# Edge rows carry a column of ones, and each group of edges is loaded by four DMAs instead of one

## The chip, the cores and the metric

The kernel runs on one core of a Trainium2 chip. The metric is the device time of one execution in microseconds (us); lower is better. The engines are TensorE (PE in the rows; PEld is its weight load), VectorE (DVE), ScalarE (ACT), GpSimd (POOL) and SyncE (SP), which here only issues DMAs.

## What is computed

A graph with 6,250 nodes and 100,000 edges, 128 features, fp32, two layers. `dst` is sorted.

```python
h = maximum(layernorm(x), 0)
deg = segment_sum(ones, dst);  iso = deg == 0
for Wn, Ws, Wi in two layers:
    msg = (h[src] + edge_attr) @ Wn.T
    agg = segment_sum(msg, dst) / maximum(deg, 1)[:, None]
    h = agg + where(iso, h @ Wi.T, h @ Ws.T)
    h = where(h >= 0, h, SLOPE * h)
out = x + h
```

The kernel sums rows before it multiplies by `Wn`: for each node the sum of `h[src]`, the sum of `edge_attr` rows and the degree. The sums over edge rows and the degrees are the same in both layers and are computed in layer 0 alone.

## The kernel before

**Edges.** They are cut into 66 groups of 1536 (`GROUPS`, the last one short). A group is 4 units (`QUADS`) of 384 edges; in a unit, partition p holds 3 edges (`SLOTS`) that follow each other in memory, 1536 bytes. As `dst` is sorted, the edges of a unit touch at most 32 nodes (`U`), those of a group at most 160 (`WIN`). If some input breaks this, a flag sends all engines into a general path, which the measured input doesn't take.

**Events.** Each group is an event. For it VectorE builds `unit_hot` (line 1217), fp32 one-hot matrices of 128 edges by 32 nodes, 12 in all, and `place` (line 1224), which puts the 4 x 32 unit nodes into 160 columns. TensorE sums the edge rows of the group (`event_sums`, side 'E', line 1499): 12 products of a one-hot matrix (stationary, 32 columns) with 128 columns of edge rows, four units side by side in the array, three slots accumulated. They go to columns 0 to 127 of `p_u`. Then come three products (line 1507) of all 128 one-hot columns, read as bf16 (`unit_ones`, the upper halves of the fp32 values), with a single column of ones; they give the degree part in column 128. For groups that aren't treated densely, side 'H' does the same 12 products with gathered rows of `h`, into columns 129 to 256. ScalarE copies `p_u` to `u_sb` (line 921), `event_place` (lines 1524, 1525, 1527) multiplies by `place`, and VectorE adds to the block sums `acc` and `acc_d` (lines 1234, 1237). In layer 0 events are 'E' (edge side alone, 34 groups) or 'B' (both, 32), in layer 1 'H'.

**Dense part.** For the other groups the sum of `h[src]` is a product with a matrix of edge counts. Per chunk of 128 edges VectorE builds one-hot tables (lines 1172, 1177, 1182; four per batch of four chunks), TensorE multiplies them (`chunk`, line 1486), VectorE adds the result to `packed` (line 1204), ScalarE unpacks it (line 938), and TensorE multiplies it with `h` split into three bf16 parts (line 1552).

**Blocks.** There are 25 blocks of 256 nodes. When all edge events of a block are added in layer 0, `degree_columns` (line 1534) turns the degrees from a row of `acc_d` (one partition) into two columns of `p_deg`, by two fp32 products with one partition of weights and one moving column; VectorE makes `rdeg`, `met` and `iso` of them. SP stores the block's edge sums to memory (`store_sums`, line 699), VectorE clears them (lines 1251, 1252), and SP loads them back for the block's turn (`e_in`, line 676). The rest of a block's work is `turn_rows` (1559), `weigh` (1564, 1565), ScalarE's copies (955, 961) and VectorE's `rows_out` (1280 to 1304).

**Order.** A planner (`make_plan`) deals all of this out over ticks, one chunk per tick, with costs of its own for each piece. Each engine runs its part of each tick in a fixed order and waits on semaphores. A count product waits for the addition of two chunks before (`k_add`). SP's queue is in that order as well: `load_edges(m + 3)` is issued at the tick in which event m's sums are copied and waits for `e_u` of event m; three buffers `edge[0..2]` rotate. Behind it in a tick stand `store_sums`, `load_block_sums`, `load_counts`, `load_block_rows` (668), `store_counts` (706) and `store_block` (691). The first three groups are loaded right after `s_tables`, which VectorE signals at the end of its set-up (line 1155).

Of the kernel before, what the change touches and what calls it, by code (L numbers as in the profile page):

```python
# [6 lines left out]
def gnn_program(nc, x, src, dst, edge_attr, Wn0, Ws0, Wi0, Wn1, Ws1, Wi1, out):  # L7
# [315 lines left out]
    edge_full = edge_attr[0:FULL * GROUP, :].rearrange("(s j p k) d -> p s j (k d)", j=QUADS, p=P, k=SLOTS)  # L323
    edge_tail = edge_attr[FULL * GROUP:EDGES, :].rearrange("(p k) d -> p (k d)", k=2)
# [6 lines left out]
    with ctx:  # L331
# [3 lines left out]
        def sem(name):  # L335
# [20 lines left out]
        rows_space = sb("rows_space", [P, 6 * CHUNKS * D])  # L356
        gath = [rows_space[:, i * CHUNKS * D:(i + 1) * CHUNKS * D].rearrange("p (q d) -> p q d", d=D) for i in range(3)]
        edge = [rows_space[:, (3 + i) * CHUNKS * D:(4 + i) * CHUNKS * D].rearrange("p (q d) -> p q d", d=D)
                for i in range(3)]
# [9 lines left out]
        def step_parts(layer, part, k):  # L369
# [40 lines left out]
        unit_ones = [hot_space[:, hots_w + i * UNIT_W:hots_w + (i + 1) * UNIT_W].bitcast(bf16).rearrange(  # L410
            "p (k w t) -> p k w t", k=SLOTS, t=2)[:, :, :, 1] for i in range(3)]
# [7 lines left out]
        ones_b = sb("ones_b", [P, 2], bf16)  # L419
# [13 lines left out]
        x_idx = sb("x_idx", [P, CHUNKS], i32)  # L433
# [8 lines left out]
        s_tbad = sb("s_tbad", [1, 8])  # L442
        s_gap = as_rows(hT)[0:GROUPS, 80:104]
        s_bad = sb("s_bad", [GROUPS, 8])
        s_worst = sb("s_worst", [GROUPS, 1])
# [121 lines left out]
        for h, n in enumerate(H_ORDER):  # L567
            s = (plan0.events[n] if n < plan1.event0 else plan1.events[n - plan1.event0])[1]
            gath_counts[h % 3] += 16 * (CHUNKS if s < FULL else 2)
            gath_total.append(gath_counts[h % 3])  # L570
        FIRST_H1 = sum(kind == 'B' for kind, _ in plan0.events)
# [45 lines left out]
        def _(sp):  # L617
# [24 lines left out]
            def load_edges(m):  # L642
# [4 lines left out]
                if s < FULL:  # L647
                    sp.dma_start(to[:, :, :].rearrange("p (j k) d -> p j (k d)", k=SLOTS), edge_full[:, s, :, :]
                                 ).then_inc(e_edge[m % 3], 16)
                else:  # L650
                    sp.dma_start(to[0:TAIL_P, 0:2, :].rearrange("p k d -> p (k d)"), edge_tail).then_inc(e_edge[m % 3], 16)
# [121 lines left out]
            with sp.If(mixed_sp != 0):  # L773
                with sp.Fori(0, FULL) as s:
                    sp.wait_ge(x_win, s * TILES + 1)
                    mark(sp)
                    sp.dma_start(edge[0][:, :, :].rearrange("p (s j k) d -> p s j (k d)", s=1, k=SLOTS),
                                 edge_full[:, ds(s, 1), :, :]).then_inc(x_edge, 16)
                sp.wait_ge(x_win, FULL * TILES + 1)
                sp.dma_start(edge[0][0:TAIL_P, 0:2, :].rearrange("p k d -> p (k d)"), edge_tail).then_inc(x_edge, 16)  # L780
# [228 lines left out]
        def _(dve):  # L1009
# [141 lines left out]
            dve.tensor_scalar(val_tab[:, :], t_tile, 1.0, None, ALU.add)  # L1151
# [508 lines left out]
```

## Time and profile before

| | us |
|---|---|
| median of 3 runs | 1115.08 (1112.7 to 1115.78) |
| the profiled execution | 1116.51 |
| its span in the profile | 1114.0 |
| TensorE busy (matmuls) | 940.0 (84%) |
| VectorE busy | 666.0 (60%) |
| GpSimd busy | 651.1 (58%) |
| ScalarE busy | 533.1 (48%) |
| mean granted TensorE clock | 0.93 |
| DMA traffic | 185.39 MB |

Busy times are of instructions on the engine; DMA issues and waits don't count. Shares are of the span. A granted clock of 1.00 is 2.4 GHz, 0.50 is 1.2 GHz. An fp32 product appears as two records. The durations of TensorE's records contain the way through the array, so back to back they overlap; what a product costs in a stream is read from start to start.

### The profile page before, as it was taken

What the parts mean: (1) busy time and instruction counts of PE and PEld (TensorE: products, weight loads), DVE (VectorE), ACT (ScalarE), POOL (GpSimd) and SP (SyncE); (2) the same over time, 40 slices, a digit from 0 to 9 for tenths busy, and PEclk for the clock granted to TensorE, in tenths of its full rate; (3) what the DMA queues carried; (4) which work ended last, traced back from release to release, by engine and by line L of the source; (5) the groups of instructions that cost most, each with busy time, mean ns of one, the idle gap of its engine ahead of it and who ended that gap; (6) DMA issues with size and microseconds to landing.
All of it is one profiled execution on the core that took longest, in us unless ns stands there. A gap on an engine that the chain in (4) does not pass through costs nothing. (4 is left out here: it accounts for less than half of the span.)

```text
span 1114.0 us, 26015 instructions
## 1 busy us (share of the span) xinstructions
PE 940.0 (84%) x9038; PEld 720.5 (65%) x9038; DVE 666.0 (60%) x2148; ACT 533.1 (48%) x535; POOL 651.1 (58%) x652
## 2 busy tenths in 40 slices
PE   2137888898888999979989898397999999999995
PEld 1114666576565766657767576275778888888883
DVE  5988676776767767777867877557522222221224
ACT  6811524254242461525533550872376667666641
POOL 2078777775756556766775000677777776576610
PEclk9996888899989999979999999689899999999997
DMA  6354757766576675777776421322266868576511
GB/s 165 111 162 134 243 173 222 205 221 200 161 213 198 191 225 176 235 207 215 209 217 182 148 86 34 113 61 72 62 175 169 241 170 239 168 208 200 164 51 33
DMA packets 160758, 185.39 MB, mean 166 GB/s; under 512 B 15874, under 2 KB 137202, under 8 KB 160628
## 3 DMA queue, kind: packets, MB, share of 16 engines
q1 hardware_dynamic: 136942, 138.52, 41.2%
q0 software_dynamic: 20480, 41.98, 13.6%
q10 hardware_dynamic: 3206, 3.20, 1.0%
q8 instruction: 75, 1.23, 0.5%
q14 instruction: 55, 0.45, 0.1%
HBM read 143.88 MB, written 39.77 MB: 165 GB/s over the span
## 5 line engine op out<-in xcount | busy, mean ns | idle before, releaser
L823 POOL DMA_INDIRECT rows_space<-h_rows,idx x640 | 643.6, 1006 | 413.1 <-issue 185.7
L1552 PE MATMUL p_all<-x_space,space 128*128 128x256 bf16 x4500 | 581.2, 279 | 21.4 <-ACT x_space L938 13.3
L1552 PEld LDWEIGHTS p_all<-x_space,space 128*128 128x128 bf16 x4500 | 451.6, 101 | 116.7 <-issue 16.9
L938 ACT ACTIVATE x_space<-space 128x2176 bf16<-128x2176 uint8 x180 | 349.7, 1976 | 44.8 <-PE p_all L1552 26.4
L1204 DVE TENSOR_TENSOR space<-space,p_all 128x238 f32 x516 | 203.9, 395 | 167.9 <-PE p_all L1486 121.2
L1486 PE MATMUL p_all<-hot_space 128*128 128x238 bf16 x516 | 191.7, 375 | 99.4 <-DVE space L1204 52.9
L921 ACT ACTIVATE u_sb<-p_all 128x257 f32<-128x257 f32 (+2 forms) x89 | 28.3, 318 | 293.6 <-PE p_all L1499 149.4
L1486 PEld LDWEIGHTS p_all<-hot_space 128*128 128x128 bf16 x516 | 58.6, 114 | 139.6 <-issue 74.3
L1499 PE MATMUL p_all<-rows_space,hot_space 128*32 128x128 f32 x2844 | 116.7, 300 | 1.1 <-issue 1.0
L1280 DVE SCALAR_TENSOR_TENSOR y<-p_all,met,mean 128x128 f32<-128x128 f32 x100 | 30.3, 344 | 140.7 <-ACT mean L961 140.5
L1499 PEld LDWEIGHTS p_all<-rows_space,hot_space 128*32 128x32 f32 x2844 | 79.5, 118 | 34.2 <-issue 32.5
L1177 DVE TENSOR_TENSOR hot_space<-iota_code,code_tab 128x476 bf16<-128x476 bf16 x258 | 100.3, 389 | 0.0
L1234 DVE TENSOR_TENSOR acc<-acc,p_all 128x160 f32<-128x160 f32 (+6 forms) x132 | 38.2, 297 | 80.9 <-PE p_all L1527 80.8
L961 ACT ACTIVATE mean<-p_all,rdeg 128x128 f32<-128x128 f32 x100 | 31.1, 362 | 83.5 <-PE p_all L1565 74.2
L955 ACT ACTIVATE hT<-p_all 128x256 f32<-128x256 f32 x50 | 19.1, 382 | 108.3 <-PE p_all L1559 99.4
L1565 PE MATMUL p_all<-wsT,hT 128*128 128x256 f32 x200 | 65.3, 411 | 0.0
L949 ACT ACTIVATE space<-space 128x2176 int32<-128x2176 int32 x29 | 57.0, 2012 | 0.5
L1172 DVE TENSOR_TENSOR hot_space<-iota_lane,lane_tab 128x512 bf16<-128x512 bf16 x129 | 53.2, 412 | 1.8 <-issue 1.8
L1182 DVE TENSOR_TENSOR hot_space<-hot_space,val_tab 128x512 bf16<-128x512 bf16 x129 | 53.0, 411 | 0.0
L1217 DVE TENSOR_TENSOR hot_space<-iota,rel 128x384 f32<-128x384 f32 x89 | 48.5, 545 | 0.0
L1564 PE MATMUL p_all<-wnT,agg 128*128 128x128 f32 x200 | 43.6, 302 | 2.4 <-ACT hT L955 2.4
L1564 PEld LDWEIGHTS p_all<-wnT,agg 128*128 128x128 f32 x200 | 34.1, 208 | 6.9 <-ACT hT L955 3.6
(145 smaller groups left out, 590.6 us busy)
## 6 DMA issues: line engine op xcount, KB each, us to landing
rows_space<-in_edge_attr SPq DMA_DIRECT2D x65, 768.0 KB
count_units<-space SPq DMA_DIRECT2D x24, 1088.0 KB, 9.7
space<-count_units SPq DMA_DIRECT2D x24, 1088.0 KB
rows_space<-h_rows,idx POOLq DMA_INDIRECT x640
h_in<-h_rows SPq DMA_DIRECT2D x50, 128.0 KB
e_in<-e_sums SPq DMA_DIRECT2D x50, 128.0 KB
h_rows<-x_space SPq DMA_DIRECT2D x5, 640.0 KB, 3.3
e_sums<-acc SPq DMA_DIRECT2D x25, 128.0 KB, 2.9
```

The costliest lines, as they stand in the source:

```text
L823: pool.indirect_dma_start(out=to[:, q, :], out_offset=None, in_=h_dram[layer][:, :], in_offset=bass.IndirectOffsetOnAxis(ap=idx[:, s, q:q ...
L938: act.activation(piece_sb[:, n % PIECES, 0:g, half * UNIT_C:(half + 1) * UNIT_C], packed_u8[:, 0:g, at:at + UNIT_C, r], ACT.Copy).then_inc ...
L949: act.activation(packed[:, :, at:at + UNIT_C], packed[:, :, at:at + UNIT_C], ACT.Copy, scale=0.0).then_inc(k_clear, 1)
L1172: dve.tensor_tensor(lane_hot[i][:, :, :], iota_lane[:, :, :], lane_tab[:, c:c + HB].unsqueeze(1).broadcast_to([P, P, HB]), ALU.is_equal).t ...
L1177: dve.tensor_tensor(code_hot[i][:, at, :], iota_code[:, at, :], code_tab[:, c:c + HB].unsqueeze(1).broadcast_to([P, CODES // 2, HB]), ALU. ...
L1182: dve.tensor_tensor(lane_hot[i][:, :, :], lane_hot[i][:, :, :], val_tab[:, c:c + HB].unsqueeze(1).broadcast_to([P, P, HB]), ALU.mult).then ...
L1204: dve.tensor_tensor(into, into, p_cnt[i % 2].rearrange("p (g w) -> p g w", w=CW), ALU.add).then_inc(k_add, 1)
L1486: nc.tensor.matmul(p_cnt[c % 2], lane_hot[i][:, :, k], code_hot[i][:, :, k], start=True, stop=True).then_inc(k_cnt, 1)
L1499: ins = nc.tensor.matmul(p_u[U * j:U * j + U, at:at + D], unit_hot[i][:, k, j, :], table[:, SLOTS * j + k, :], start=(k == 0), stop=(k == ...
L1552: ins = nc.tensor.matmul(p_prod[mg % 2], h_parts[:, part, GT * r + g, :], piece_sb[:, n % PIECES, g, :], start=(r == 0 and i == 0), stop=( ...
L1564: nc.tensor.matmul(p_blk[j][:, 0:D], pairs[:, :, j], wnT[:, layer, :], start=True, stop=True)
L1565: ins = nc.tensor.matmul(p_blk[j][:, D:3 * D], hT[:, j, :], wsT[:, layer, :], start=True, stop=True)
```

## The change

The edge buffers `edge[i]` get rows of 129 elements (`EDGE_W`) instead of 128. Element 128 of each row is set to 1.0 once, by VectorE, after the set-up has done with the space (three strided fills; one more chained wait). The edge sums take 129 columns, so that column 128 of `p_u` comes with them, and the three products of line 1507 with `unit_ones` are gone. As the rows in SBUF are no longer back to back, a group is loaded by four DMAs, one per unit, each of 128 partitions x 3 runs of 512 bytes in SBUF; the semaphore counts are summed up accordingly (`edge_total`). `degree_columns` reads the upper halves of `acc_d` as bf16 and multiplies with a bf16 one. Small tiles (`x_idx`, `s_tbad`, `s_bad`, `s_worst`) are laid over others to make room. The parts of the diff left out do the same in the general path.

```diff
@@ -320,8 +320,8 @@
     def folds_before(chunk):
         return sum(fold_after(m) <= chunk for m in FOLDS)
 
-    edge_full = edge_attr[0:FULL * GROUP, :].rearrange("(s j p k) d -> p s j (k d)", j=QUADS, p=P, k=SLOTS)
-    edge_tail = edge_attr[FULL * GROUP:EDGES, :].rearrange("(p k) d -> p (k d)", k=2)
+    edge_full = edge_attr[0:FULL * GROUP, :].rearrange("(s j p k) d -> p s j k d", j=QUADS, p=P, k=SLOTS)
+    edge_tail = edge_attr[FULL * GROUP:EDGES, :].rearrange("(p k) d -> p k d", k=2)
     x_full = x[0:(BLOCKS - 1) * BLOCK, :].rearrange("(b p j) d -> p b (j d)", p=P, j=2)
     x_tail = x[(BLOCKS - 1) * BLOCK:NODES, :].rearrange("(p j) d -> p (j d)", j=2)
     out_full = out[0:(BLOCKS - 1) * BLOCK, :].rearrange("(b p j) d -> p b (j d)", p=P, j=2)
@@ -353,10 +353,12 @@
         piece_sb = x_space[:, :].bitcast(bf16).rearrange("p (i g w) -> p i g w", i=PIECES, g=GT)
         x_hot = x_space[:, 0:CHUNKS * P].rearrange("p (q w) -> p q w", w=P)
 
-        rows_space = sb("rows_space", [P, 6 * CHUNKS * D])
+
+        EDGE_W = D + 1
+        rows_space = sb("rows_space", [P, 3 * CHUNKS * D + 3 * CHUNKS * EDGE_W])
         gath = [rows_space[:, i * CHUNKS * D:(i + 1) * CHUNKS * D].rearrange("p (q d) -> p q d", d=D) for i in range(3)]
-        edge = [rows_space[:, (3 + i) * CHUNKS * D:(4 + i) * CHUNKS * D].rearrange("p (q d) -> p q d", d=D)
-                for i in range(3)]
+        edge = [rows_space[:, 3 * CHUNKS * D + i * CHUNKS * EDGE_W:3 * CHUNKS * D + (i + 1) * CHUNKS * EDGE_W].rearrange(
+            "p (q d) -> p q d", d=EDGE_W) for i in range(3)]
         STEP_W = NB * 2 * D
         h1_sb = [rows_space[:, 3 * CHUNKS * D + i * STEP_W:3 * CHUNKS * D + (i + 1) * STEP_W] for i in range(3)]
 
@@ -407,8 +409,6 @@
         s_lo = hot_space[0:1, 0:LO].rearrange("o (q s) -> o q s", q=CHUNKS)
         s_loi = hot_space[0:1, LO:2 * LO].bitcast(i32)
         s_off = hot_space[0:1, 2 * LO:3 * LO].bitcast(i32)
-        unit_ones = [hot_space[:, hots_w + i * UNIT_W:hots_w + (i + 1) * UNIT_W].bitcast(bf16).rearrange(
-            "p (k w t) -> p k w t", k=SLOTS, t=2)[:, :, :, 1] for i in range(3)]
         place = [sb(f"place{i}", [P, WIN]) for i in range(3)]
         place_b = [place[i][:, :].bitcast(bf16).rearrange("p (w t) -> p w t", t=2)[:, :, 1] for i in range(3)]
         u_sb = [sb(f"u_sb{i}", [P, 2 * D + 1]) for i in range(2)]
@@ -416,7 +416,7 @@
         acc = sb("acc", [P, 5, 2, BLOCK])
         acc_d = sb("acc_d", [1, 5, BLOCK])
         ones = sb("ones", [P, P])
-        ones_b = sb("ones_b", [P, 2], bf16)
+        ones_b = sb("ones_b", [1, 2], bf16)
         ident = sb("ident", [P, P])
         wnT = sb("wnT", [P, 2, D])
         wsT = sb("wsT", [P, 2, 2 * D])
@@ -430,7 +430,7 @@
         agg = [sb(f"agg{i}", [P, BLOCK]) for i in range(2)]
         mean = sb("mean", [P, 2, D])
         y = [sb(f"y{i}", [P, 2, D]) for i in range(2)]
-        x_idx = sb("x_idx", [P, CHUNKS], i32)
+        x_idx = hot_space[:, hots_w:hots_w + CHUNKS].bitcast(i32)
 
         def as_rows(buffer):
             return buffer[:, :, :].rearrange("p j d -> p (j d)")
@@ -439,10 +439,10 @@
         s_tail_i = agg[0][0:1, 0:TAIL_E].bitcast(i32)
         s_tail = agg[1][0:1, 0:TAIL_E]
         s_tgap = [as_rows(y[i])[0:1, 0:TAIL_E] for i in range(2)]
-        s_tbad = sb("s_tbad", [1, 8])
+        s_tbad = place[0][0:1, 0:8]
         s_gap = as_rows(hT)[0:GROUPS, 80:104]
-        s_bad = sb("s_bad", [GROUPS, 8])
-        s_worst = sb("s_worst", [GROUPS, 1])
+        s_bad = place[1][0:GROUPS, 0:8]
+        s_worst = place[1][0:GROUPS, 16:17]
         s_start = sb("s_start", [GROUPS, 1])
         s_val = mean[0:GROUPS, 0, :].rearrange("s (j r) -> s j r", r=U)
         s_all = as_rows(hT)[0:1, 0:GROUPS + 8]
@@ -568,6 +568,10 @@
             s = (plan0.events[n] if n < plan1.event0 else plan1.events[n - plan1.event0])[1]
             gath_counts[h % 3] += 16 * (CHUNKS if s < FULL else 2)
             gath_total.append(gath_counts[h % 3])
+        edge_total, edge_counts = [], [0, 0, 0]
+        for n, (_, s) in enumerate(plan0.events):
+            edge_counts[n % 3] += 16 * (QUADS if s < FULL else 1)
+            edge_total.append(edge_counts[n % 3])
         FIRST_H1 = sum(kind == 'B' for kind, _ in plan0.events)
 
         def acc_slot(layer, b, s):
@@ -645,10 +649,11 @@
                 s = plan0.events[m][1]
                 to = edge[m % 3]
                 if s < FULL:
-                    sp.dma_start(to[:, :, :].rearrange("p (j k) d -> p j (k d)", k=SLOTS), edge_full[:, s, :, :]
-                                 ).then_inc(e_edge[m % 3], 16)
+                    for j in range(QUADS):
+                        sp.dma_start(to[:, SLOTS * j:SLOTS * j + SLOTS, 0:D], edge_full[:, s, j, :, :]
+                                     ).then_inc(e_edge[m % 3], 16)
                 else:
-                    sp.dma_start(to[0:TAIL_P, 0:2, :].rearrange("p k d -> p (k d)"), edge_tail).then_inc(e_edge[m % 3], 16)
+                    sp.dma_start(to[0:TAIL_P, 0:2, 0:D], edge_tail).then_inc(e_edge[m % 3], 16)
 
             def load_step(k):
 
...
@@ -1148,9 +1155,11 @@
 
             link(dve.tensor_scalar(t_tile, t_r, 32512.5, -32257.5, ALU.mult, ALU.add))
             link(dve.tensor_tensor(t_tile, t_tile, t_r, ALU.mult))
-            dve.tensor_scalar(val_tab[:, :], t_tile, 1.0, None, ALU.add)
+            link(dve.tensor_scalar(val_tab[:, :], t_tile, 1.0, None, ALU.add))
             dve.wait_ge(s_wc, 3)
-            link(dve.memset(s_gap[:, 0:1], 0.0))
+            for i in range(3):
+                ins = dve.memset(edge[i][:, :, D:EDGE_W], 1.0)
+            link(ins)
             dve.wait_ge(s_zeroed, 2)
             dve.sem_inc(s_tables, 1)
 
@@ -1493,23 +1502,20 @@
                 at_least(pe, e_usb, n)
                 units, slots = (QUADS, SLOTS) if s < FULL else (1, 2)
 
-                def sums(table, at):
+                def sums(table, at, width):
                     for k in range(slots):
                         for j in range(units):
-                            ins = nc.tensor.matmul(p_u[U * j:U * j + U, at:at + D], unit_hot[i][:, k, j, :],
+                            ins = nc.tensor.matmul(p_u[U * j:U * j + U, at:at + width], unit_hot[i][:, k, j, :],
                                                    table[:, SLOTS * j + k, :], start=(k == 0), stop=(k == slots - 1))
                     return ins
 
                 if side == 'E':
-                    pe.wait_ge(e_edge[n % 3], 16 * (n // 3 + 1))
-                    sums(edge[n % 3], 0)
-                    for k in range(SLOTS):
-                        ins = nc.tensor.matmul(p_u[:, D:D + 1], unit_ones[i][:, k, :], ones_b[:, 0:1], start=(k == 0),
-                                               stop=(k == SLOTS - 1))
+                    pe.wait_ge(e_edge[n % 3], edge_total[n])
+                    ins = sums(edge[n % 3], 0, EDGE_W)
                 else:
                     h = H_ORDER.index(n)
                     pe.wait_ge(e_gath[h % 3], gath_total[h])
-                    ins = sums(gath[h % 3], D + 1)
+                    ins = sums(gath[h % 3], D + 1, D)
                 if side == 'H' or kind == 'E':
                     ins.then_inc(e_u, 1)
 
@@ -1528,12 +1534,17 @@
                                            start=True, stop=True)
                 ins.then_inc(e_w, 1)
 
-            def degree_columns(slot):
+            def degree_columns(slot, few):
+
                 done[0] += 1
+                table = acc_d[:, slot, :]
                 for j in range(2):
-                    ins = nc.tensor.matmul(p_deg[:, j:j + 1],
-                                           acc_d[:, slot, :].rearrange("o (p j) -> o p j", j=2)[:, :, j], ones[0:1, 0:1],
-                                           start=True, stop=True)
+                    if few:
+                        halves = table.bitcast(bf16).rearrange("o (p j t) -> o p j t", j=2, t=2)[:, :, j, 1]
+                        ins = nc.tensor.matmul(p_deg[:, j:j + 1], halves, ones_b[0:1, 0:1], start=True, stop=True)
+                    else:
+                        ins = nc.tensor.matmul(p_deg[:, j:j + 1], table.rearrange("o (p j) -> o p j", j=2)[:, :, j],
+                                               ones[0:1, 0:1], start=True, stop=True)
                 ins.then_inc(e_deg, 1)
 
             def product(layer, n_, i0, i1):
@@ -1588,7 +1599,7 @@
                             assert placed >= added_by(0, b, False)
                             pe.wait_ge(e_add, placed)
                             at_least(pe, e_rdeg, rdeg_count[b] - 1)
-                            degree_columns(slot_of_block(b))
+                            degree_columns(slot_of_block(b), True)
                         if t in plan.stage_at:
                             i = plan.block0 + plan.stage_at[t]
                             pe.wait_ge(b_row[i % 2], 16 * (i // 2 + 1))
...
```

## Rows read from the trace of the kernel before

**Rows 1.** Window, us; busy us of PE, PEld, DVE, ACT, POOL; clock, DMA share, GB/s.

```profile
68.00:683.00 615.00, 544.71 (x5469) 391.51 (x5469) 458.39 (x1517) 241.69 (x242) 375.79 (x367) 0.92 0.62 188
```

**Rows 2.** TensorE's waits, 68 to 683 us: total, times, longest.

```profile
PE p_all L1486 <- DVE space L1204: 39.6, 44, 2.5
PE p_all L1486 <- DVE hot_space L1182: 25.8, 23, 2.4
```

**Rows 3.** VectorE's waits, 68 to 683 us: total, times, longest.

```profile
DVE space L1204 <- PE p_all L1486: 94.5, 112, 2.5
...
DVE acc_d L1251 <- DMA e_sums<-acc: 3.9, 1, 3.9
DVE met L1243 <- PE p_all L1534: 3.7, 7, 0.9
...
DVE agg L1263 <- DMA e_in<-e_sums: 0.6, 1, 0.6
```

**Rows 4.** TensorE's timeline, 290 to 302.5 us: start, us, line, count.

```profile
290.03 0.86 PE L1499 MATMUL p_all<-rows_space,hot_space 128*32 128x128 f32 x24
290.83 0.23 PE L1507 MATMUL p_all<-ones_b,hot_space 128*128 128x1 bf16 x3
290.92 0.37 PE L1486 MATMUL p_all<-hot_space 128*128 128x238 bf16 x1
291.11 1.16 PE L1552 MATMUL p_all<-x_space,space 128*128 128x256 bf16 x9
292.11 0.44 PE L1524 MATMUL p_all<-place,u_sb 128*128 128x160 f32 x2
...
295.84 0.63 PE L1534 MATMUL p_all<-ones,acc_d 1*128 1x1 f32 x4
296.40 0.38 PE L1486 MATMUL p_all<-hot_space 128*128 128x238 bf16 x1
...
297.90 0.23 PE L1525 MATMUL p_all<-place,u_sb 128*1 128x160 bf16 x1
298.06 0.54 PE L1527 MATMUL p_all<-place,u_sb 128*128 128x160 f32 x2
...
301.00 0.37 PE L1486 MATMUL p_all<-hot_space 128*128 128x238 bf16 x1 [1.32 <-DVE space L1204]
```

**Rows 5.** TensorE's timeline behind gathered-side sums.

```profile
314.45 0.86 PE L1499 MATMUL p_all<-rows_space,hot_space 128*32 128x128 f32 x24
315.24 0.28 PE L1552 MATMUL p_all<-x_space,space 128*128 128x256 bf16 x1
```

**Rows 6.** Groups of instructions: busy us, mean ns, idle before.

```profile
L1524 PE MATMUL p_all<-place,u_sb 128*128 128x160 f32 x132 | 33.0, 334 | 2.5 <-ACT u_sb L921 1.4 <-issue 0.8
...
L1527 PE MATMUL p_all<-place,u_sb 128*128 128x160 f32 x110 | 28.1, 338 | 0.7 <-DVE place L1224 0.7
```

**Rows 7.** VectorE's timeline at the end of the set-up.

```profile
57.04 0.06 DVE L1153 MEMSET hT<- 66x1 f32 x1
```

**Rows 8.** SP's timeline, DMA issues, two places.

```profile
57.31 1.48 SPq L648 DMA_DIRECT2D rows_space<-in_edge_attr  x3
...
448.26 2.72 SPq L648 DMA_DIRECT2D rows_space<-in_edge_attr  x2
```

**Rows 9.** TensorE's timeline, the sums of groups 0 and 44.

```profile
67.98 1.51 PE L1499 MATMUL p_all<-rows_space,hot_space 128*32 128x128 f32 x24
...
466.01 0.86 PE L1499 MATMUL p_all<-rows_space,hot_space 128*32 128x128 f32 x24
```

**Rows 10.** Windows of loads alone: edge groups, then counts (columns of rows 1).

```profile
59.50:65.50 6.00, 1.72 (x5) 0.49 (x5) 4.87 (x12) 1.27 (x1) 4.73 (x5) 1.00 1.07 379
862.00:868.00 6.00, 6.00 (x74) 5.15 (x71) 0.00 (x0) 3.27 (x5) 4.48 (x6) 1.00 0.99 294
```

**Rows 11.** Windows at one fall of the clock (columns of rows 1).

```profile
271.50:302.10 30.60, 28.78 (x320) 21.07 (x318) 22.22 (x75) 5.28 (x12) 18.48 (x19) 1.00 0.55 162
302.10:312.30 10.20, 6.18 (x46) 3.63 (x46) 8.25 (x29) 4.70 (x4) 7.55 (x8) 0.50 0.80 236
```

More of the change, by code:

```diff
@@ L776, in _ @@
                     mark(sp)
-                    sp.dma_start(edge[0][:, :, :].rearrange("p (s j k) d -> p s j (k d)", s=1, k=SLOTS),
-                                 edge_full[:, ds(s, 1), :, :]).then_inc(x_edge, 16)
+                    for j in range(QUADS):
+                        sp.dma_start(edge[0][:, SLOTS * j:SLOTS * j + SLOTS, 0:D],
+                                     edge_full[:, ds(s, 1), j, :, :].rearrange("p s k d -> p (s k) d")).then_inc(x_edge, 16)
                 sp.wait_ge(x_win, FULL * TILES + 1)
-                sp.dma_start(edge[0][0:TAIL_P, 0:2, :].rearrange("p k d -> p (k d)"), edge_tail).then_inc(x_edge, 16)
+                sp.dma_start(edge[0][0:TAIL_P, 0:2, 0:D], edge_tail).then_inc(x_edge, 16)
+                sp.sem_inc(x_edge, 16 * (QUADS - 1))
                 for layer in range(2):
@@ L1608, in _ @@
                         if not layer:
-                            pe.wait_ge(x_edge, s * 16 + 16)
+                            pe.wait_ge(x_edge, s * 16 * QUADS + 16 * QUADS)
                         mark(pe)
@@ L1620, in _ @@
                                     nc.tensor.matmul(p_all[0:1, 2, 0:P], ones[:, 0:1], x_hot[:, q, :], start=begin, stop=end)
-                                    ins = nc.tensor.matmul(p_all[:, 1, 0:P], edge[0][:, q, :], x_hot[:, q, :],
+                                    ins = nc.tensor.matmul(p_all[:, 1, 0:P], edge[0][:, q, 0:D], x_hot[:, q, :],
                                                            start=begin, stop=end)
@@ L1631, in _ @@
                         mark(pe)
-                        degree_columns(0)
+                        degree_columns(0, False)
                         pe.wait_ge(b_ht, i + 1)
```

## Prediction

> **What bounds the kernel now.** I read the split by stretch first, then the groups of instructions, the waits of each engine, and last the timeline around the operations that the change touches. The change acts only in layer 0, on events 0 to 65, whose work lies between about 68 and 683 us. There TensorE is busy 544.7 of 615 us (89%), VectorE 458.4, ScalarE 241.7, and the DMA engines stand at 0.62 of their time [rows 1]. The reader is to see two things. TensorE has the least idle time, so work taken from it can shorten the stretch. But it isn't alone: in the same stretch it waits for VectorE 39.6 us at the count additions' release (line 1204) and 25.8 us at the finished one-hot tables (line 1182), 65.4 us together, and hardly for anything else [rows 2]. VectorE waits for TensorE's count products (line 1486) 94.5 us, and for the degree columns (line 1534) 3.7 us, 98.2 us together [rows 3]. The two engines hand the path to and fro within a few microseconds, because a count product waits for the addition two chunks earlier and the addition waits for the product. A rough share of the path for TensorE is therefore 98.2 / (98.2 + 65.4) = 0.60. It is an estimate: waits are not path lengths. No wait of TensorE is for an edge transfer.
>
> **The change part by part.**
>
> *The three one-column products of an event (line 1507) go.* Successive starts in the timeline give the price: they start at 290.83, the next product at 290.92, which is 0.09 us for three [rows 4]. Does the product behind them really move up by that? With them, line 1507 starts 0.80 us after its sums (290.03 to 290.83); without them, behind the sums of the other side, the next product starts 0.79 us after (314.45 to 315.24) [rows 4, 5]. So the successor takes their place, and the 0.09 us is the whole saving. 66 events x 0.09 = 5.9 us.
>
> *The degree columns (line 1534) become single-pass bf16 products.* Now each of a block's two products is two records, because the operands are fp32: four records (x4) run from 295.84 to the next start at 296.40, 0.56 us [rows 4]. For 25 blocks that is 14.0 us. The new form, two bf16 products with 128 weight columns and one moving column, has the removed line 1507 as its nearest row: 0.03 us each, so 0.06 a block. The other bound is the bf16 product with one partition of weights and 160 moving columns (line 1525), 0.16 us from 297.90 to 298.06 [rows 4], so 0.32 a block. The saving is between 25 x 0.24 = 6.0 and 25 x 0.50 = 12.5 us. The shape is that of line 1507, so I take 0.08 a block and 12.0 us.
>
> *The edge sums get 129 columns instead of 128.* Twelve products of one side take 0.80 us [rows 4]; one column in 128 of it is 0.006 us, times 66 is 0.4 us lost. Here the trace leaves something open: rows 516 bytes apart put the moving operand at other offsets. That an operand's layout can cost is seen from line 1486, whose 238 columns, read with a step of four elements, take 0.19 us from start to start (290.92 to 291.11), while line 1552's 256 contiguous columns take 1.00 / 9 = 0.11 (291.11 to 292.11) [rows 4]. The changed rows keep their step of one, only the offset moves. For weights an offset of 129 elements costs nothing: line 1527 reads there and line 1524 at offset 0, with 0.338 and 0.334 us [rows 6]. I take nothing, and as upper bound a doubled pass: 0.80 x 66 = 53 us.
>
> TensorE's sum is 5.9 + 12.0 - 0.4 = 17.5 us less work, 11.1 to 18.4 by the bounds of the second term.
>
> *What of it shortens the stretch.* With a share of 0.60 it would be 10.5 us. Where a second chain runs closely beside the first, part is lost again when the path changes over, so I take 0.55: 9.6 us. Work freed ahead of a wait for VectorE only makes that wait longer.
>
> *Start of the loops.* VectorE gets one more chained wait, and three fills of 36 strided values for one fill, which took 0.06 us [rows 7]. Three such and a chained wait come, by my estimate, to at most 0.3 us more before the tables are signalled. TensorE waits there, so 0.3 us is on the path.
>
> *Four loads for one.* 65 groups give 195 more issues on SP. Three issues in a row take 1.48 us at 57.31 [rows 8], 0.49 each, so the three more of a group take 1.5 us, and all 195 take 96 us of SP's time in 615. Behind a load stand, in SP's order, stores of block sums, loads of block rows and sums, and stores of rows. They come 1.5 us later when they directly follow a load. When the rings are full an issue holds SP longer (2.72 us for two at 448.26 [rows 8]), and that could come four times as often. What hides it: load 44, one of the two issued at 448.26, is used by the sums at 466.01 [rows 8, 9], 17.8 us later, because three buffers rotate and a group is asked for when the sums three events earlier end. Only group 0 is close: issued at 57.31, used at 67.98 [rows 8, 9]. Its four loads go first, so it loses 1.5 of those 10.7 us. The block loads are asked for two blocks ahead, and all the waits for sums coming in are 0.6 us [rows 3].
>
> *Runs of 512 bytes.* The nearest pair of rows: the first three groups, in runs of 1536 bytes, move at 379 GB/s with the engines full; the loads of the counts, also cut into 512-byte runs in SBUF, at 294 GB/s [rows 10]. 65 x 0.786 MB = 51.1 MB take 135 us at the one rate and 174 at the other. 39 us more in 615 raise the share from 0.62 to 0.68. The cover is the same 17 us of lead, so the cost is nothing; without the cover it would be 0.6 us a group.
>
> *The memory that is overlaid* (flags in the place tiles, the general path's indices in the one-hot space) is used before the loops or in the other branch and costs nothing.
>
> The sum: 9.6 - 0.3 = 9.3 us. The profiled execution took 1116.5 us beside its span of 1114.0, which gives 1107.2; the median of the runs shown lies 1.4 us lower, at 1115.1, and gives 1105.8. I say **1106 us**.
>
> **The rivals.**
>
> *The waits take it all.* VectorE has four one-hot operations and four count additions for each batch of four chunks, and sets the pace wherever TensorE waits for line 1204 or 1182. If those places lie mostly behind the shortened work, the 65.4 us of waits grow and the end stays: 1112 to 1117 us. For it: TensorE waits 1.32 us for line 1204 before 301.00, a few microseconds behind the degree columns of 295.84 [rows 4]. Against it: degree columns and removed products also stand in stretches like that from 290.03 to 298.06, whose rows name no idle time [rows 4]. Chance 0.15.
>
> *All of it arrives.* If VectorE and ScalarE are carried along, the 17.5 us come in full: 1116.5 - 17.2 = 1099.3, or 1098 against the median. For it speaks VectorE's large wait for TensorE. Chance 0.10.
>
> *The transfers become late, the other side.* The place is SP's order at a block's end: store of the sums, the clearing that waits for it (line 1251, on VectorE), the load of the sums. VectorE already waits 3.9 us there, once [rows 3]. If each of 24 stores comes 1.5 us later by SP and 0.6 us by the fuller rings, and nothing is left of the lead, VectorE loses 24 x 2.1 = 50 us, of which 0.40 (its share of the path) is 20 us: 1105.8 + 20 = 1126 us. It decides once the lead of these stores is under 2.1 us; one wait in 24 says that it seldom is. Chance 0.07.
>
> *The clock falls more often.* The granted clock was 1.00, so 2.4 GHz, from 271.5 to 302.1, where TensorE was busy 28.78 of 30.6 us, and 0.50, so 1.2 GHz, from 302.1 to 312.3, after the gap of 1.32 us; there it was busy 6.18 of 10.2 us [rows 4, 11]. Over the stretch the mean is 0.92 [rows 1]. Less work without less waiting gives longer gaps. Work done in such a stretch at half the clock costs at most 5.1 us more. Two more of them take the gain away (1106 + 10 = 1116 us), four give 1106 + 20 = 1126 us. The Trainium skill, "TensorE: Matmul & The Clock Gate", section "Part 1: The HAM clock gate (the "warmup" mystery)", has the same rule, that activity releases the throttle; by it the slower outcome needs longer gaps and not merely less work. The trace agrees. Chance 0.03 for slower; what it takes in smaller doses is in the range.
>
> **How the numbers follow.** The forecast, 1100 to 1111 us, has 0.65. A change under 0.3% (3.3 us) can't be told from none in this kernel. Faster by more: 0.65 + 0.10 = 0.75; within: 0.15; slower by more: 0.07 + 0.03 = 0.10. The range of 1099 to 1117 takes in the forecast, the case of no gain, and about half of the full saving; beyond it stay the two slower cases, the doubled pass, and the rest of the full saving, under 2 in 10.
>
> **What would show it.** In the changed profile: no one-column products behind the edge sums; two records instead of four for a block's degree columns, with the next start 0.06 to 0.3 us behind; the twelve edge sums still 0.80 us from first start to the next product; TensorE's busy time in layer 0 lower by 15 to 18 us, its waits for VectorE higher by some 7; 260 edge loads and a DMA share near 0.68; no wait of TensorE for an edge transfer. The prediction is wrong if the edge sums take longer than 0.85 us (the offset costs), if VectorE's waits for stored or loaded sums exceed 10 us (the transfers are late), or if the mean clock of layer 0 leaves 0.90 to 0.94.

## The result: 0.85% faster, 1106.4 us against 1106 forecast

The changed kernel took 1106.37 us in the median (1101.54 to 1107.42, 6 runs), the kernel before 1113.89 us in the same measurement (1110.94 to 1116.07). The ratio is 0.9915, with a 95% interval from 0.9894 to 0.9936: faster beyond the 0.3% that this kernel's measurement can tell from nothing. A second measurement of the same pair (run e5 below) gave 0.9927 (0.9901 to 0.9953). The mean of the two ratios, 0.9921, is a gain of 8.8 us; the sum of the prediction had 9.3.

The stretch of layer 0 in the changed profile, to hold against [rows 1]. The columns are window, us, busy us (x records) of PE, PEld, DVE, ACT, POOL, granted clock, DMA share, GB/s:

```profile
68.00:683.00 615.00, 534.44 (x5260) 378.78 (x5260) 463.68 (x1539) 243.54 (x245) 376.53 (x368) 0.91 0.66 189
```

TensorE is busy 10.3 us less in the same window. The window also holds some work that lay behind 683 us before, as the kernel is ahead by then: VectorE's last clearing of block sums in layer 0 starts at 665.6 us, where it started at 675.2. So a window that ends 9.6 us earlier holds the same work:

```profile
68.00:673.40 605.40, 528.18 (x5224) 374.80 (x5225) 457.27 (x1520) 242.53 (x242) 376.53 (x368) 0.92 0.67 191
```

Over the same work TensorE is busy 16.5 us less (544.71 to 528.18), in 245 records fewer. That is what the prediction asked for, 15 to 18 us. The DMA share rose from 0.62 to 0.66.

TensorE's timeline around a 'B' event, against [rows 4, 5]:

```profile
287.21 0.87 PE L1508 MATMUL p_all<-rows_space,hot_space 128*32 128x129 f32 x24
288.01 0.44 PE L1570 MATMUL p_all<-ident,h_in 128*128 128x128 f32 x2
288.29 0.37 PE L1495 MATMUL p_all<-hot_space 128*128 128x238 bf16 x1
288.59 0.86 PE L1508 MATMUL p_all<-rows_space,hot_space 128*32 128x128 f32 x24
289.39 0.22 PE L1544 MATMUL p_all<-ones_b,acc_d 1*128 1x1 bf16 x2
289.54 0.38 PE L1495 MATMUL p_all<-hot_space 128*128 128x238 bf16 x1
```

Three things are to be seen. The edge sums with 129 columns at the new pitch take 0.80 us to the next start (287.21 to 288.01), as the gathered side with 128 columns does (288.59 to 289.39). So neither the column nor the offset costs anything beyond the 0.01 us that the rows resolve. The next product follows at once where the one-column products stood. The degree columns are two records, 0.15 us to the next start (289.39 to 289.54), where they were four in 0.56 us [rows 4].

TensorE's waits and VectorE's waits in that stretch, changed kernel (us in total, times, longest), against [rows 2, 3]:

```profile
PE p_all L1495 <- DVE space L1213: 45.8, 55, 3.6
PE p_all L1495 <- DVE hot_space L1191: 30.1, 30, 2.2
```

```profile
DVE space L1213 <- PE p_all L1495: 98.4, 118, 2.3
...
DVE acc_d L1260 <- DMA e_sums<-acc: 5.5, 1, 5.5
DVE agg L1272 <- DMA e_in<-e_sums: 5.1, 2, 3.4
...
DVE met L1252 <- PE p_all L1544: 0.6, 2, 0.3
```

TensorE waits 75.9 us for VectorE instead of 65.4. Over the same work, up to 673.4 us, it is 73.1 us, so 7.7 us of the freed work became waiting. VectorE's waits for stored and loaded block sums grew from 3.9 + 0.6 = 4.5 us to 10.6 us. This is over the 10 us at which the prediction calls itself wrong on the transfers. In the profile of e5, the same kernel again, they are 8.8 us. No wait of TensorE is for an edge transfer.

The loads. SP's issues of them (count, ns min/median/max of one), and the window in which only the first groups move, against [rows 8, 10]:

```profile
L653 SPq DMA_DIRECT2D rows_space<-in_edge_attr x260: 539/622/5007, 57.6 to 607.4; - x130
```

```profile
59.50:65.50 6.00, 1.63 (x5) 0.48 (x5) 5.04 (x12) 1.27 (x1) 4.48 (x6) 1.00 1.00 272
```

An issue takes SP 0.62 us in the median, and with the DMA engines full the groups move at 272 GB/s, where they moved at 379.

### The profile page after: what moved, and what is told of

Read it like the earlier page. It is cut to its first block and busy times, and to the rows that moved or that the text cites. A ratio compares the mean times of both kernels' runs of the same rounds, so it can differ in the third digit from the quotient of the medians.

```text
span 1103.8 us, 25717 instructions
## 1 busy us (share of the span) xinstructions
PE 921.4 (83%) x8790; PEld 703.1 (64%) x8790; DVE 664.3 (60%) x2150; ACT 533.2 (48%) x535; POOL 652.9 (59%) x652
## 5 line engine op out<-in xcount | busy, mean ns | idle before, releaser
L1508 PE MATMUL p_all<-rows_space,hot_space 128*32 128x129 f32 (+1 forms) x2844 | 116.0, 299 | 0.9 <-issue 0.2
```

Source lines behind the costliest of these rows:

```text
L1508: ins = nc.tensor.matmul(p_u[U * j:U * j + U, at:at + width], unit_hot[i][:, k, j, :], table[:, SLOTS * j + k, :], start=(k == 0), stop=(k ...
```

## The experiments

The theory before them: a little over half of the work taken from TensorE shortens the run, and the loads cost nothing ("share theory"). The rival: the saved work arrives whole, and the new loads take about 8 us of it back ("give-back"). The result fits both. All ratios are to the kernel before, measured beside the same runs.

### e1: the bf16 degree columns alone

```diff
-            def degree_columns(slot):
+            def degree_columns(slot, few):
...
-                            degree_columns(slot_of_block(b))
+                            degree_columns(slot_of_block(b), True)
```

The body of `degree_columns` is that of the change; everything else is as before.

> The kernel before with only the degree columns in bf16; edge rows, loads and the one-column products as before. TensorE's work falls by about 12 us. Share theory (a little over half of TensorE's saved work shortens the run, the loads cost nothing): 0.55 x 12 = 6.6 us faster than before, ratio 0.994. Rival, give-back (the whole saved work arrives, and the new loads take about 8 us back): here no load is changed, so 12 us faster, ratio 0.989.

Measured: 0.9922 (0.9897 to 0.9948), 8.7 us faster. It lies between the two theories, and its interval holds the share theory's 0.994. A repetition is told under e12.

### e2: the column of ones and the four loads alone

The edit is to the changed kernel:

```diff
-                            degree_columns(slot_of_block(b), True)
+                            degree_columns(slot_of_block(b), False)
```

> The changed kernel with the degree columns as fp32 products again, as before. What is left is the column of ones, the loss of the one-column products (5.5 us of TensorE's work) and the four loads. Share theory: 0.55 x 5.5 - 0.5 = 2.5 us faster than before, ratio 0.998. Give-back: 5.5 - 8 = 2.5 us slower than before, ratio 1.002.

Measured: 0.9958 (0.9939 to 0.9978), 4.7 us faster. Give-back had this slower, and the interval excludes that. The 0.998 of the share theory lies just outside it too: the gain is larger than both had it.

### e3: the layout and its loads alone

The edit is to the changed kernel. The sums read 128 of the 129 columns, and the three one-column products are back:

```diff
-                    ins = sums(edge[n % 3], 0, EDGE_W)
+                    sums(edge[n % 3], 0)
+                    for k in range(SLOTS):
+                        ins = nc.tensor.matmul(p_u[:, D:D + 1], unit_ones[i][:, k, :], ones_b[:, 0:1], start=(k == 0),
+                                               stop=(k == SLOTS - 1))
...
-                            degree_columns(slot_of_block(b), True)
+                            degree_columns(slot_of_block(b), False)
```

> The kernel before with only the pitch of 129 and four loads of 512-byte runs for each group; the fills of ones are there, but the sums take 128 columns, and the one-column products and fp32 degree columns are as before. Share theory: 0 to 1 us slower than before (the later start alone), ratio 1.000 to 1.001. Give-back: about 8 us slower, ratio 1.007.

Measured: 1.0014 (0.9997 to 1.0030), so 1.6 us slower, with no change just inside the interval and 8 us far outside. Give-back in that size falls. VectorE's waits for the block sums in this kernel, though, are those of the changed one:

```profile
DVE acc_d L1262 <- DMA e_sums<-acc: 6.0, 2, 5.4
DVE agg L1274 <- DMA e_in<-e_sums: 4.3, 2, 2.7
```

From e3 to e2 only the three one-column products go and the 129th column comes. The ratio falls by 0.0056, 6.2 us, for a priced saving of 5.9 us.

### e4: four issues with the old runs

```diff
-                    sp.dma_start(to[:, :, :].rearrange("p (j k) d -> p j (k d)", k=SLOTS), edge_full[:, s, :, :]
-                                 ).then_inc(e_edge[m % 3], 16)
+                    for j in range(QUADS):
+                        sp.dma_start(to[:, SLOTS * j:SLOTS * j + SLOTS, :].rearrange("p k d -> p (k d)"),
+                                     edge_full[:, s, j, :]).then_inc(e_edge[m % 3], 16)
```

> The kernel before with each group loaded by four DMAs in runs of 1536 bytes; rows stay at a pitch of 128 and everything else is as before. Share theory: no change, ratio 1.000. Give-back: if the issues on SP are what costs, most of the 8 us appears here (ratio 1.006); if the short runs are, 1.000 here and 1.007 in the layout run.

Measured: 1.0014 (0.9998 to 1.0031). Time doesn't tell e3 from e4, so 5 us more of waits for block sums need not lengthen the run. The waits differ: 5.3 us for the block sums against 10.3 in e3, and an issue of 0.43 us in the median against 0.62 in the changed kernel.

```profile
DVE acc_d L1256 <- DMA e_sums<-acc: 4.4, 1, 4.4
...
DVE agg L1268 <- DMA e_in<-e_sums: 0.9, 1, 0.9
```

So it is the 512-byte runs, three times as many, that make block sums late, more than the number of issues. The other profiles agree: these waits are 2.9 and 4.1 us with the old loads (e12, e1), and 8.2 to 10.6 us in every kernel that has the new ones issued together without other traffic (e2, e3, e5, e6, e7 and the change). Whether the longer issues on SP or the transfers themselves do it isn't told apart.

### e5: the whole change again

> The whole change, once more beside the kernels of this call. The two parts alone gave ratios of 0.9922 and 0.9958, which add up to 0.988. If they add, 0.988; if the path changes over to VectorE when both are taken, between 0.989 and 0.992 as first measured (0.9915).

Measured: 0.9927 (0.9901 to 0.9953).

### e6: more work for TensorE

```diff
-                for j in range(2):
+                for j in (0, 1) if few else (0, 1, 0, 1, 0, 1):
...
-                            degree_columns(slot_of_block(b), True)
+                            degree_columns(slot_of_block(b), False)
```

The products are fp32 again and each pair is done three times, so a block has 12 records for 2.

> The changed kernel with more work on TensorE: the degree columns are fp32 products again and each block's pair is done three times over, 12 records for 2. That adds about 12 + 2 x 14 = 40 us to TensorE's work in layer 0. Share theory: at least 0.55 x 40 = 22 us slower than the changed kernel, so about 12 us slower than before, ratio 1.011, and up to 40 us (ratio 1.027) as TensorE becomes the only limit. Rival, the degree columns act through VectorE's wait for them (line of the degrees) and not through TensorE's time: then VectorE's waits for the degree columns grow by 25 x 1.6 = 40 us in its row.

Measured: 1.0173 (1.0139 to 1.0208). Against e5 that is 27 us slower. The price of the added work is in TensorE's timeline:

```profile
301.39 1.57 PE L1546 MATMUL p_all<-ones,acc_d 1*128 1x1 f32 x12
302.90 0.39 PE L1495 MATMUL p_all<-hot_space 128*128 128x238 bf16 x1
```

302.90 - 301.39 = 1.51 us for 0.15, so 25 x 1.36 = 34 us of work, not the 40 of the expectation. 27 of 34 is a share of 0.81, and 0.66 to 0.95 with the two intervals. The rival told in the expectation, that the columns act through VectorE's wait for them, has its row too:

```profile
DVE met L1252 <- PE p_all L1546: 19.7, 17, 2.8
```

This wait rose from 0.6 to 19.7 us, not to 40, so it may carry part of the effect. This run doesn't separate the two ways; from e3 to e2 this wait hardly moves (4.1 us, then 2.8), and the share is no smaller, though less certain (see below).

### e7: more work for VectorE

```diff
+                for k in range(SLOTS) if n < plan1.event0 else ():
+                    ins = dve.tensor_tensor(unit_hot[i][:, k, :, :], iota[:, 0:U].unsqueeze(1).broadcast_to([P, QUADS, U]),
...
+                if n < plan1.event0:
+                    ins.then_inc(e_ready, 1)
+                    return
```

In layer 0 three instructions of 128 elements stand in the place of one of 384.

> The changed kernel with more work on VectorE: in layer 0 the one-hot matrices of an event are built by three instructions of 128 elements instead of one of 384, about 0.29 us more for each of 66 events, 19 us. Share theory, VectorE's share 0.40: 7.6 us slower than the changed kernel, ratio to before 0.998. If TensorE alone limits the loops: 0 to 2 us slower than the changed kernel, ratio 0.992. If VectorE does: 19 us slower, ratio 1.008.

Measured: 0.9962 (0.9944 to 0.9980), 3.9 us slower than e5. The work added, from the groups of instructions (busy us, mean ns of one):

```profile
L1227 DVE TENSOR_TENSOR hot_space<-iota,rel 128x128 f32<-128x128 f32 x198 | 45.1, 279 | 0.0
...
L1233 DVE TENSOR_TENSOR hot_space<-iota,rel 128x384 f32<-128x384 f32 x23 | 12.5, 543 | 0.0
```

(3 x 0.279 - 0.543) x 66 = 19 us. 3.9 of 19 is a share of 0.20, half of the 0.40 expected. With the two intervals (about 0.3% together) it could be 0.03 to 0.38. TensorE's share is clearly the larger one.

### e8: the edge traffic doubled

```diff
+                    sp.dma_start(copy_dram[s, :, :, :], edge_full[:, s, :, :, :].rearrange("p j k d -> p j (k d)")
+                                 ).then_inc(x_copied, 16)
```

> The changed kernel with every full edge group moved a second time, as a copy from memory to memory (786 KB read and written, one issue more for a group, on SP behind the group's loads). Nothing waits for the copies but the end. DMA traffic in layer 0 rises by 51 MB read and 51 MB written. If transfers have the lead that the prediction gave them, under 3 us slower than the changed kernel, ratio to before 0.992 to 0.995. If SP's queue and the rings are near the point where stores and loads of block sums come late, over 8 us slower (ratio above 0.999), with VectorE's waits for stored and loaded sums growing beyond the 10.6 us of the changed kernel.

The copy goes from memory to memory, as one more issue of each group on SP.

Measured: 1.0339 (1.0304 to 1.0375), 46 us slower than e5. Of the two expectations the second holds (over 8 us slower), by far. The stretch (columns as above) and VectorE's waits:

```profile
68.00:683.00 615.00, 506.10 (x4954) 353.44 (x4955) 430.89 (x1431) 232.84 (x230) 375.38 (x368) 0.91 0.88 266
```

```profile
DVE acc_d L1264 <- DMA e_sums<-acc: 33.5, 6, 11.7
...
DVE agg L1276 <- DMA e_in<-e_sums: 14.9, 5, 6.1
```

Twice the edge traffic and TensorE still names no wait for an edge load; the lead of the loads holds. VectorE's clearing and totals don't have such a lead. They wait 48.4 us instead of 9 to 11, and TensorE waits 104.3 us for VectorE instead of 76 to 77. This is the place that the prediction's transfer rival named. The run adds traffic and issues together, so it doesn't say which of them makes the sums late.

### e9 to e11: the loads moved in SP's queue

What e8 shows in the large should be there in the small in the changed kernel. SP's timeline and VectorE's clearing, changed kernel:

```profile
384.43 4.58 SPq L711 DMA_DIRECT2D count_units<-space  x2
389.05 6.36 SPq L653 DMA_DIRECT2D rows_space<-in_edge_attr  x4
395.45 0.61 SPq L704 DMA_DIRECT2D e_sums<-acc  x1
```

```profile
401.51 0.27 DVE L1260 MEMSET acc_d<- 1x256 f32 x1 [5.47 <-DMA e_sums<-acc]
```

The store of a block's sums stands behind two stores of counts and the four loads of a group, which hold SP for 11 us, and VectorE waits 5.47 us to clear the slot. Three kernels change that order. In e9 the four loads are dealt out over four ticks, unit j alone in each call:

```diff
-                        if t in plan.copy_at and not layer:
-                            m = plan.copy_at[t]
-                            if m + 3 < len(plan0.events):
-                                load_edges(m + 3)
+                        for j in range(QUADS) if not layer else ():
+                            if t - j in plan.copy_at and plan.copy_at[t - j] + 3 < len(plan0.events):
+                                load_edges(plan.copy_at[t - j] + 3, j, j + 1)
```

> The changed kernel with the four loads of a group issued one per tick, in the tick of the copy and the three behind it, so that stores and loads of block sums slip in between on SP. If the four loads in a row cost something through the block sums (VectorE waits 10.6 us for stored and loaded sums in the changed kernel, 4.5 before), those waits fall to about 5 us and the run gets 1 to 3 us faster than the changed kernel, ratio to before 0.989 to 0.991. If those waits are not on the path, no change: 0.992.

In e10 the call `load_edges(m + 3)` is the same, with its four loads together, but last in its tick instead of first.

> The changed kernel with a group's four loads issued last in their tick on SP, behind stores and loads of block sums and rows. Expected as in the spread run but weaker, as only transfers of the same tick get ahead: 0 to 1 us faster than the changed kernel, ratio to before 0.991 to 0.992. Risk: the loads stand behind a wait of the queue and come late; then TensorE shows waits for edge transfers.

e11 is e9 with the three fills of ones behind the signal that the tables are ready:

```diff
-            for i in range(3):
-                ins = dve.memset(edge[i][:, :, D:EDGE_W], 1.0)
-            link(ins)
             dve.wait_ge(s_zeroed, 2)
             dve.sem_inc(s_tables, 1)
+            for i in range(3):
+                dve.memset(edge[i][:, :, D:EDGE_W], 1.0)
```

> The spread run with the three fills of ones moved behind the signal that the tables are ready. The first count product starts 0.3 to 0.7 us earlier than in the changed kernel. Time: as the spread run or 0.5 us less, which the ratio can't tell; read from the profile.

Measured: e9 0.9881 (0.9859 to 0.9903), e10 0.9895 (0.9872 to 0.9918), e11 0.9887 (0.9863 to 0.9911). The mean of the three is 0.9888, that of the change's two measurements 0.9921: 3.7 us faster, with about 0.2% of uncertainty on the difference, so more than nothing. The gain over the change is larger than expected: 1 to 3 us for e9, 0 to 1 for e10. They are the best kernels here, 1.0 to 1.2% faster than the kernel before, and can't be told from each other in time. As e10 issues its four loads together, dealing them out isn't what the gain needs; the place in the order is enough. The same place in e9, SP and then VectorE:

```profile
393.60 0.70 SPq L704 DMA_DIRECT2D e_sums<-acc  x1
394.34 1.28 SPq L653 DMA_DIRECT2D rows_space<-in_edge_attr  x2
```

```profile
398.20 0.27 DVE L1259 MEMSET acc_d<- 1x256 f32 x1 [2.91 <-DMA e_sums<-acc]
```

Directly behind it stands TensorE, in the changed kernel and then in e9:

```profile
402.77 0.37 PE L1495 MATMUL p_all<-hot_space 128*128 128x238 bf16 x1 [3.59 <-DVE space L1213]
```

```profile
399.46 0.37 PE L1494 MATMUL p_all<-hot_space 128*128 128x238 bf16 x1 [0.40 <-DVE space L1212]
```

TensorE's wait goes from 3.59 us to 0.40. The starts of VectorE's clearings show it block by block. Up to the twelfth the two profiles of the change (386.2 and 387.0 us) and those of e9, e10 and e11 (386.6, 386.1, 387.2) are level. At the fourteenth the change is at 441.5 in both, the other three at 436.8, 436.9 and 437.5, so 4 to 5 us ahead, and at the last they are 3.5 to 6 ahead. The changed kernel's other waits for block sums, 5.1 us in all, lie before the twelfth clearing and have cost nothing by then. The kernel before had a wait of 3.9 us at the same place [rows 3]. The new orders weren't tried on it, so part of their gain may be the order's own and not only a loss made good.

The wait is 2.91 us instead of 5.47 (e10 has none there), and over the stretch VectorE waits 3.6 + 1.2 = 4.8 us for block sums in e9, as before the change:

```profile
DVE acc_d L1259 <- DMA e_sums<-acc: 3.6, 2, 2.9
...
DVE agg L1271 <- DMA e_in<-e_sums: 1.2, 2, 0.9
```

The fills: the first count products start at 60.39 us in the changed kernel and at 60.06 in e11, against 59.82 before. These starts scatter by 0.5 to 0.8 us between profiles of kernels with the same start (60.21 to 60.74 in nine with the fills in place, 59.30 to 60.12 in four without), and e11's lies near both. The wait in the brackets scatters less: 14.27 us in all four without fills, 14.73 to 14.75 in all nine with them, 14.65 in e11. So the changed start costs 0.48 us, and moving the fills gives back 0.1 of it, not the 0.3 to 0.7 expected. The rows of before, the changed kernel and e11 (start, us):

```profile
59.82 0.59 PE L1486 MATMUL p_all<-hot_space 128*128 128x238 bf16 x2 [14.27 <-DVE hot_space L1182]
```

```profile
60.39 0.59 PE L1495 MATMUL p_all<-hot_space 128*128 128x238 bf16 x2 [14.75 <-DVE hot_space L1191]
```

```profile
60.06 0.59 PE L1493 MATMUL p_all<-hot_space 128*128 128x238 bf16 x2 [14.65 <-DVE hot_space L1189]
```

### e12: the degree columns alone, again

> The bf16 degree columns alone once more, beside other runs of before. It gave 0.9922, the whole change 0.9915 and 0.9927. If the two parts overlap (both take TensorE time that in part only lengthens the wait for VectorE), 0.992 again. If its first ratio was high by chance and the parts add, 0.9955.

Measured: 0.9944 (0.9923 to 0.9965). With e1 the mean is 0.9933, 7.5 us. Together with e2 the parts would give 0.9933 x 0.9958 = 0.9891, and the whole gave 0.9921. The difference of 0.003 is about as large as its uncertainty, so whether the two parts overlap stays open. The measured 0.9944 lies between the two expectations.

## Why the prediction came out right

The forecast of the time was right. Its mechanism was right in kind: work taken from TensorE arrives in part, and the rest becomes waiting for VectorE (7.7 us over the same work, with some 7 forecast). But two of its steps were off in opposite directions, by 3.5 and 3.7 us, so that the number fitted to within 1 us is in part luck.

**The work taken from TensorE** was 16.2 us instead of 17.5. The one-column products went at their price of 5.9 us, and e3 against e2 shows 6.2 us of time for them. The degree columns were the mis-sized term: 0.15 us a block and not the 0.08 chosen, within the bounds of 0.06 and 0.32. Neither row taken as a bound has its shape, one partition and 128 columns of weights (`1*128`). Line 1507 has 128 partitions of weights; line 1525, which the prediction calls a product with one partition of weights, has 128 partitions and one column (`128*1` in [rows 4]). That makes 25 x 0.41 = 10.3 us saved and not 12.0. The 129th column and the new offset cost nothing that shows, where 0.4 us and, at the far bound, 53 us had stood. The bounds of the prediction's sum are misadded: 5.9 + 6.0 - 0.4 and 5.9 + 12.5 - 0.4 give 11.5 to 18.0, not 11.1 to 18.4; the forecast doesn't use them.

**The share of it that shortens the stretch** was put at 0.55, and this was too low. The runs give 0.81 for added TensorE work (e6), 7.5 / 10.3 = 0.73 for the degree columns (e1, e12, with an uncertainty of 0.2), 1.05 for the one-column products (e3 to e2, with an uncertainty of some 0.4), and 0.20 for VectorE's work (e7). Of these, only e6 excludes 0.55 by itself, and part of its effect may go through VectorE's wait. With the loads moved, e9 to e11 are 12.5 us faster than before for 16.2 us of work, which is 0.77 if none of it is the order's own. The step that failed is the one that divided the path by the waits, 98.2 to 65.4: the slopes of e6 and e7 are 0.81 and 0.20, where the waits gave 0.60 and 0.40. Why the waits mislead is argued, not shown: a wait says that an engine was early, not for how long the other had been the limit. With 0.81 the saving is 13.1 us, not 9.6.

**"So the cost is nothing" for the loads** was the other miss. The lead covers the edge rows even with doubled traffic. But the prediction's own rival, the stores of block sums behind the loads on SP, isn't only an alternative to the forecast. It happens in part: 6.1 us more of VectorE's waits, of which the one at a single block's end reaches TensorE, and 3.7 us of time that e9 to e11 win back. The price of an issue was also low: four take 4 x 0.62 = 2.5 us of SP where one took 0.38, so 2.1 us more per group, not 1.5. That full rings are what makes some issues longer is the prediction's reading; the rows give the time of such an issue (up to 5.0 us), not its cause. The rate of short runs was near: 272 GB/s against the 294 of the count loads; the DMA share came to 0.66, with 0.68 forecast.

**The start** lost 14.75 - 14.27 = 0.48 us, with 0.3 forecast.

So 13.1 - 0.5 = 12.6 us without the late block sums, for 12.5 measured in e9 to e11. Less the 3.7 us that these win back it is 8.9 us, for 8.8 measured and 9.3 forecast from 9.6 - 0.3. The 3.7 is itself the difference between those runs and the change, so the second line is no check beyond the first.

**The rivals.** That the waits take it all is refuted by the result; over the same work TensorE's waits for VectorE grew by 7.7 us, and a part of that stands behind the late block sums. That all of it arrives isn't shown either: even e9 to e11 bring 12.5 of 16.2 us. The transfers did become late, but for about 4 us and not 20. The mean granted clock of the stretch is 0.91 after 0.92, within the 0.90 to 0.94 that the prediction gave. In the profile of e5 it is 0.95, outside them, and that execution took 1104.1 us against the 1105.7 of the change's profile. So 0.04 of the clock went with 1.6 us at most, and it moves nothing of the account above.

The rule quoted from the Trainium skill ("DMA: Bandwidth & Descriptors", "How a descriptor splits into AXI transactions") would have made the edge traffic cost up to half as much again, by the estimate in the prediction. The section says this of bytes that are fetched, so of the reading side; here it is the side written, in SBUF, that lies off the boundary. The rate with the engines full fell from 379 to 272 GB/s, which is 1.39 times the time, and the rule would allow that. But the count loads, at 294 GB/s in runs of 512 bytes, are off the boundary too, as their rows in SBUF are 654 elements apart. So the prediction was wrong that no row shows such a run: its own price of 174 us came from one. No run here has short runs that all start on the boundary, so length and offset aren't told apart.

## What to carry to other kernels

Where two engines hand the path to and fro, add a known amount of work to each and read the slope (e6, e7), instead of dividing by their waits: here it was 0.81 to 0.20, where the waits said 0.60 to 0.40. A transfer with a long lead can be free for its own reader and still cost something through what stands behind it in its queue. Ask for the lead of those too, and issue the short transfers with little lead first: here that turned 0.8% into 1.0 to 1.2%, with the loads dealt out (e9, e11) or merely put last (e10). Waits in a total aren't equal: of the changed kernel's 10.6 us for block sums, 5.1 cost nothing that shows, and the single one of 5.5 us went with a loss of 4 to 5. To find the one that matters, hold the starts of the same instruction in two kernels against each other.

## What the runs showed of the hardware beyond expectation

- An issue on SP took 0.38 us in the median for 512 runs of 1536 bytes, 0.43 us for 128 such runs, and 0.62 us for 384 runs of 512 bytes. Neither the bytes nor the number of runs alone set it.
- Doubling the edge traffic took the DMA share in layer 0 only from 0.66 to 0.88 and cost 46 us (with one more issue for each group). VectorE's waits for a store or load to land were 10.6 us at a share of 0.66 and 48.4 us at 0.88, so they appear before the DMA engines are full on average.
- Once loaded, fp32 rows at a pitch of 516 bytes stream into TensorE as fast as rows at 512: 0.80 us for twelve products in both.
